# Attention stacks and shift placed by transfers between partitions, float32 probabilities in four column groups

## The diff under test

The stacks are no longer built by TensorE. The projection weights are permuted so that the first of each pair of heads lies in partitions 0 to 63 and the second in 64 to 127, and twelve transfers for each stack copy the parts to its rows. The shift (the negated maximum as two bf16 parts) becomes two more rows of the query stack, against rows of ones in the key stack, also filled by transfers. Each exponential is taken once, in float32. `values` now has the values as the stationary side and the float32 probabilities as the moving side, four heads in four column groups of 32; its result is head-major, is copied out once for each batch and transposed back by `heads_back`. In layer 1 the whole key-side bias is added by VectorE to both banks. In the last layer, the 16-row float32 `f3_in` matmuls become bf16 matmuls over 96 stacked rows, with 6 instead of 8 buffers between and `f3_in` three instead of four steps ahead.

```diff
+KS = NSEG * DH
+KX = KS + 2
-VW = 3 * (DH + 1)
+VW = 32
+        def query_rows(eng, g):
+            for n, part in enumerate(X_PARTS):
+                row = 64 * g + DH * n
+                eng.dma_start(qS[row:row + DH, :, :], qp[64 * g:64 * g + 64, part, :])\
+                   .then_inc(sem(f"q_stack_{g}"), 16)
...
-                    def query_stack(j):
-                        for n in range(3):
-                            last = pe.matmul(bank(6 + j % 2), W["sel_x"][:, n, j, :], qp[:, n, :],
-                                             start=n == 0, stop=n == 2)
...
+                    def values(w):
+                        b, jj = divmod(w, NK // 2)
+                        pe.wait_ge(*upto("p_ready", a, 2 * w + 2))
...
+                        for kt in range(2):
+                            for g in range(2 * HP):
+                                at = g % HP * 2 * S + kt * S
+                                last = pe.matmul(ps[32 * g:32 * g + VW, 6 + jj // 2, jj % 2 * S:(jj % 2 + 1) * S],
+                                                 vA[:, 2 * b + kt, 2 * HP * jj + g, :],
+                                                 pT[:, (2 * w + g // HP) % NPB, at:at + S],
+                                                 start=kt == 0, stop=kt == 1)
+                    def heads_back(s, b):
...
+                        for qt in range(2):
+                            for jj in range(NK // 2):
+                                at = b * S + qt * P
+                                last = pe.transpose(bank(s + qt)[:, jj * P:(jj + 1) * P], oT[:, jj, at:at + P],
+                                                    W["ident"][:])
...
-                            shift = nmT[:, b * S:(b + 1) * S].unsqueeze(1).to_broadcast([P, 2, S])
-                            pe.matmul(bank(s + hh_).rearrange("p (t k) -> p t k", t=2),
-                                      W["sel_m"][:, HP * j + hh_:HP * j + hh_ + 1].to_broadcast([P, P]), shift,
-                                      start=True, stop=False, skip_group_check=True)
...
-                                                 kS[row:row + KS, j, at:at + P],
-                                                 qS[row:row + KS, j, b * S:(b + 1) * S],
+                                                 kS[row:row + KX, j, at:at + P],
+                                                 qS[row:row + KX, j, b * S:(b + 1) * S],
...
-                        last = pe.matmul(bank(s), W["l3_w1"][32 * g:32 * g + HD3, ep * P:(ep + 1) * P],
-                                         qh3[32 * g:32 * g + HD3, a, :], start=True, stop=True)
+                        last = pe.matmul(bank(s), w1s[:, ep * P:(ep + 1) * P], st3[0:KS3, 4 * a + g, :],
+                                         start=True, stop=True)
...
-                        if HIGH_BY_ACT(a, v):
-                            if v >= NPB:
-                                act.wait_ge(*upto("pv", a, v - NPB + 1))
-                            act.activation(pH[:, v % NPB, :], scores, ACT.Exp)
                         act.activation(pT[:, v % NPB, :], scores, ACT.Exp).then_inc(sem("p_ready"), 1)
...
-                        dve.tensor_tensor(pL[:, v % NPB, :], pT[:, v % NPB, :], pH[:, v % NPB, :], ALU.subtract)\
-                           .then_inc(sem("p_low"), 1)
...
+                        both = ps[:, s:s + 2, :].rearrange("p g (t k) -> p g t k", t=2)
+                        full = bfull[:, 2 * b:2 * b + 2, :].unsqueeze(1).to_broadcast([P, HP, 2, S])
+                        dve.tensor_tensor(both, both, full, ALU.add).then_inc(sem("biased"), 1)
...
+                def stacks(a):
+                    sp.wait_ge(*upto("kp", a, 1))
+                    if a:
+                        sp.wait_ge(*upto("s2", a - 1, 2 * NK))
+                    key_rows(sp, 0)
+                    if a:
+                        key_rows(sp, 1)
+                    sp.wait_ge(*upto("qp", a, 1))
+                    query_rows(sp, 0)
+                    for b in range(NB):
+                        sp.wait_ge(*upto("nmT", a, b + 1))
+                        for g in range(HP):
+                            row = 64 * g + KS
+                            sp.dma_start(qS[row:row + 2, :, b * S:(b + 1) * S],
+                                         nmT[2 * NK * g:2 * NK * (g + 1), b * S:(b + 1) * S])\
+                                .then_inc(sem(f"shift_{b}"), 16)
...
+SLOTS = [("max", n) for n in range(NK + 2)] + [("shift", 0)] + [("max", n) for n in range(NK + 2, NK + 4)]
+for _n in range(NK + 4, 2 * NK):
+    SLOTS += [("max", _n), ("exp", _n - NK - 4)]
+SLOTS += [("exp", NK - 4), ("shift", 1)] + [("exp", _n) for _n in range(NK - 3, NK + 5)]
+SLOTS += [("back", 0)] + [("exp", _n) for _n in range(NK + 5, 2 * NK)]
-    "sel_x": ([P, 3, NK, P], "b"), "sel_y": ([P, 3, NK, P], "b"),
```

More of the change, by code:

```diff
@@ L77, in flamingo @@
         w2q = sb("w2q", [P, F0], bf16)
+        w1s = sb("w1s", [KS3, E3 * I3], bf16)
         wo3 = sb("wo3", [DK3, P])
@@ L95, in flamingo @@
         bfull = sb("bfull", [P, NT, S])
[L96 to L99, removed]
+        b1 = sb("b1", [P, (E0 + 1) * P])
+        b1q = b1[:, 0:NT * S].bitcast(bf16).rearrange("p (n t k) -> p n t k", n=2, t=NT)
+        wo_sum = b1[:].rearrange("p (e d) -> p e d", d=P)
         qS = sb("qS", [P, NK, T], bf16)
@@ L102, in flamingo @@
         kf = sb("kf", [P, T])
-        vf = sb("vf", [P, NT, D])
         qp = sb("qp", [P, 3, T], bf16)
[L107 to L111, removed]
+        kp = sb("kp", [P, 3, T], bf16)
+        vA = sb("vA", [P, NT, H, VW])
+        nm = sb("nm", [P, NT, HP, NK])
+        nmp = sb("nmp", [P, NT, HP, 2, NK], bf16)
         nmT = sb("nmT", [P, T], bf16)
-        osum = sb("osum", [P, NT, H, DH + 1])
         rc = sb("rc", [P, NT, H])
@@ L150, in flamingo @@
         gates3 = rl[:, 2, :].rearrange("p (n q g e) -> p n g q e", q=NEP, g=4, e=2)
-        qh3 = ex[:, 0:2, :]
+        qh3 = ex[:, 0, :]
+        rest3 = ex[:, 1, :]
+        st3 = qS
         sums3 = ex[:, 2:4, :]
         part3 = rl[:, 0:2, :]
-        f32_of = {name: t[:].rearrange("p j k -> p (j k)").bitcast(f32) for name, t in (("q", qS), ("k", kS))}
         hT_flat = hT[:].rearrange("p a c k -> p (a c k)")
         hid3 = [hT_flat[:, 2 * T * n:2 * T * (n + 1)] for n in range(4)]
[L157 to L163, removed]
+        hx = sb("hx", [P, 2, 2 * T])
+        hid3 += [hx[:, n, :] for n in range(2)]
+        gate3 = [b1[:, n * T:(n + 1) * T] for n in range(2)]
+        gate3 += [bfull[:].rearrange("p t k -> p (t k)")[:, n * T:(n + 1) * T] for n in range(2)]
+        gate3 += [m1f[:].rearrange("p t k -> p (t k)")[:, n * T:(n + 1) * T] for n in range(2)]
+        gate3 += [kf[:], acc[:].rearrange("p t d -> p (t d)")]
         gate_rows = nc.dram_tensor("f3_gate_rows", [P, T], f32).ap()
@@ L195, in slot_read, with key_rows @@
             kind, n = SLOTS[k]
-            return upto({"max": "max_ready", "shift": "nmT", "exp": "p_ready"}[kind], a, n + 1)
+            return upto({"max": "max_ready", "shift": "nmT", "exp": "p_ready", "back": "att_part"}[kind], a, n + 1)
+        def key_rows(eng, g):
+            for n, part in enumerate(Y_PARTS):
+                row = 64 * g + DH * n
+                eng.dma_start(kS[row:row + DH, :, :], kp[64 * g:64 * g + 64, part, :])\
+                   .then_inc(sem(f"k_stack_{g}"), 16)
+        def query_rows(eng, g):
+            for n, part in enumerate(X_PARTS):
+                row = 64 * g + DH * n
+                eng.dma_start(qS[row:row + DH, :, :], qp[64 * g:64 * g + 64, part, :])\
+                   .then_inc(sem(f"q_stack_{g}"), 16)
         turn_end = sem("turn_end")
@@ L216, in _ @@
             step = Chain(pool, sem("pool_step"))
[L217 to L220, removed]
+            step(pool.memset(mhalf[:], -0.5))
+            for row in (32, 96):
+                step(pool.memset(kS[row:row + 32, :, :], 1.0))
+            step(pool.memset(vA[:], 0.0))
+            pool.memset(vA[:, :, :, DH:DH + 1], 1.0)
             pool.wait_ge(sem("setup_loaded"), 16 * len(SETUP_WEIGHTS))
@@ L240, in biases @@
                 def biases():
-                    for side, parts, dst, adj in ((0, 2, b1q, W["adj_q"]), (1, 3, b1k, W["adj_k"])):
+                    for side, adj in ((0, W["adj_q"]), (1, W["adj_k"])):
                         pool.wait_ge(sem("masks_loaded"), 16 * (side + 1))
@@ L250, in biases @@
                             step(ins)
[L252 to L259, removed]
+                        if side == 0:
+                            step(pool.tensor_copy(b1q[:, 0], bfull[:]))
+                            step(pool.tensor_tensor(bfull[:], bfull[:], b1q[:, 0], ALU.subtract))
+                            step(pool.tensor_copy(b1q[:, 1], bfull[:]))
                     pool.engine_nop().then_inc(sem("l1_bias_ready"), 1)
@@ L379, in attention @@
                     L = f"l{a}_"
-                    pe.wait_ge(*upto("qp", a, 1))
```

(117 more changed lines are left out.)

195 lines of the change are left out of this document (76 added, 119 removed).

## What the kernel has to compute

```python
qh = qp.reshape(B, N, 16, 8); kh = kp.reshape(B, N, 16, 8)      # layer 0: relu projections
E = NORM * einsum('bqhd,bkhd->bhqk', qh, kh)
out = einsum('bhqk,bkhd->bqhd', softmax(E), vh)
# layer 1: + adj, mask of each batch, biases; output projection; layer 2: one shared mask
# layer 3 feed-forward: 8 sub-tokens of 16 columns, 16 experts of 64 hidden columns, the top 2 taken
h = x @ Wm + bm
t = h.reshape(-1, 16); w = softmax(t @ expert_emb); topw, topi = top_k(w, 2)
hmid = gelu(einsum('td,edi->tei', t, W1) + b1); eo = einsum('tei,eio->teo', hmid, W2) + b2
x = x + tanh(g) * (combine(eo, topi, topw).reshape(B, S, 128) @ Wo + bo)
```

## Where the time went without the edit

| | before |
|---|---|
| device time, median of 3 (lowest to highest) | 2125.42 us (2123.57 to 2126.74) |
| the profiled execution's own time | 2125.81 us |
| its span | 2124.0 us |
| TensorE busy / VectorE / ScalarE / GpSimd | 76% / 59% / 44% / 14% |
| mean granted TensorE clock | 0.799 of full speed |
| moved by DMA in the first fortieth of the span | 289 GB/s |
| second turn: layer 0 attention, first maximum to x updated | 591 to 638 us |
| second turn: layer 1 attention | 737 to 805 us |
| second turn: layer 2 attention | 857 to 910 us |
| last layer's gate rows written out, one transfer in the chain | 2.02 us |
| VectorE bias add of one bank in layer 1 | 0.70 us |
| a Gelu of 128 x 1024 on ScalarE | 1.11 us |

### Its profile

One profiled execution on the slowest core, in us unless ns is written; L12 is line 12 of the kernel. 1 busy time (PEld: TensorE's weight loads), 2 busy tenths in 40 slices (PEclk: granted clock), 3 DMA queues, 4 the chain that ended last, 5 costly groups with the idle time before them and its releaser, 6 DMA issues.

```text
span 2124.0 us, 26949 instructions
## 1 busy us (share of the span) xinstructions
PE 1619.3 (76%) x10628; PEld 809.8 (38%) x10628; DVE 1257.0 (59%) x2499; ACT 933.9 (44%) x1271; POOL 305.2 (14%) x245
## 2 busy tenths in 40 slices
PE   4778947786777993976777897489596789667958
PEld 3346323452235632344123643235312464324522
DVE  2786666544287576753448757574426766766442
ACT  0555444424364552622536535352253653445233
POOL 2060010001306002000122400200021420110003
PEclk9989968886597995987577998699557799778956
DMA  8000000001100000000200000000020000000001
GB/s 289 11 11 1 1 1 1 6 0 72 34 1 10 1 1 1 1 6 5 85 17 1 11 1 1 0 6 1 6 84 17 11 1 1 1 1 6 1 23 71
DMA packets 28972, 42.40 MB, mean 20 GB/s; under 512 B 3696, under 2 KB 18048, under 8 KB 28080
## 3 DMA queue, kind: packets, MB, share of 16 engines
q1 hardware_dynamic: 28832, 40.52, 5.6%
HBM read 38.41 MB, written 2.10 MB: 19 GB/s over the span
## 4 chain that ended last, share of the span: by engine, by line
PE 60%; DVE 24%; ACT 7%; issue 4%; DMA 2%; POOL 2%; SPq 1%; POOLq 0%; DVEq 0%; ACTq 0%
PE ps L514 5%; PE ps L683 5%; DVE nm L989 4%; PE ps L524 4%; PE ps L696 4%; PE ps L369 3%; PE ps L403 3%; PE ps L450 3%; PE ps L608 3%; PE ps L455 3%; DVE rl L1022 3%; PE ps L610 3%; PE ps L597 3%; PE ps L387 3%; DVE hT L1134 2%
## 5 line engine op out<-in xcount | busy, mean ns | idle before, releaser
L989 DVE TENSOR_REDUCE nm<-ps 128x4 f32<-128x1024 f32 x192 | 230.0, 1220 | 71.8 <-PE ps L408 71.5
L238 POOL TENSOR_TENSOR rstd<-vare,mhalf 128x4 f32<-128x4 f32 x40 | 40.4, 1011 | 1495.0 <-DVE vare L938 1457.2
L1022 DVE TENSOR_TENSOR rl<-hT,ex 128x1024 f16<-128x1024 f32 x192 | 232.2, 1219 | 26.1 <-ACT hT L784 25.0
L783 ACT ACTIVATE ex<-ps 128x1024 f16<-128x1024 f32 x164 | 168.1, 1025 | 103.8 <-DVE ps L1011 60.5
L784 ACT ACTIVATE hT<-ps 128x1024 f32<-128x1024 f32 x192 | 194.1, 1026 | 0.2
L1134 DVE SCALAR_TENSOR_TENSOR hT<-ex,rl 128x512 f32<-128x512 f32 x144 | 134.7, 956 | 73.4 <-ACT rl L804 73.3
L514 PE MATMUL ps<-w_l_wo,hT 128*128 128x128 f32 x1152 | 141.6, 284 | 33.1 <-DVE hT L1134 33.1
L514 PEld LDWEIGHTS ps<-w_l_wo,hT 128*128 128x128 f32 x1152 | 140.7, 201 | 49.9 <-DVE hT L1134 39.0
L450 PE MATMUL ps<-nmT,w_sel_m 128*128 128x512 bf16 x384 | 143.4, 402 | 11.2 <-DVE nm L989 6.9
L803 ACT ACTIVATE ex<-ps,l_exp_bias 128x512 f32<-128x512 f32 x144 | 100.9, 701 | 114.0 <-PE ps L524 73.9
L683 PE MATMUL ps<-ex,w_l_w 16*128 16x512 f32 x512 | 123.0, 1047 | 33.3 <-ACT hT L878 28.5
(11 more groups left out here) (285 smaller groups left out, 2830.0 us busy)
## 6 DMA issues: line engine op xcount, KB each, us to landing
b1k<-f_gate_rows SPq DMA_DIRECT2D x24, 256.0 KB
b1q<-f_gate_rows SPq DMA_DIRECT2D x16, 256.0 KB
bfull<-f_gate_rows SPq DMA_DIRECT2D x16, 256.0 KB
w_l_w<-in_l_w SPq DMA_DIRECT2D x3, 1024.0 KB
w_l_wo<-in_l_wo SPq DMA_DIRECT2D x1, 2304.0 KB
w_l_wi<-in_l_wi SPq DMA_DIRECT2D x1, 2304.0 KB
m<-in_mask_q SPq DMA_DIRECT2D x4, 512.0 KB, 3.5
m<-in_mask_k SPq DMA_DIRECT2D x4, 512.0 KB, 3.5
```

Source lines behind the costliest of these rows:

```text
L783: act.activation(pH[:, v % NPB, :], scores, ACT.Exp)
L989: dve.tensor_reduce(nm[:, 2 * b:2 * b + 2, HP * j:HP * j + HP].rearrange("p t g -> p g t"), ps[:, s:s + 2, :].rearrange("p g (t k) -> p g ...
L1022: dve.tensor_tensor(pL[:, v % NPB, :], pT[:, v % NPB, :], pH[:, v % NPB, :], ALU.subtract)\
```

## Timing with the edit

Change in run time: -4.2%.

| | before | after |
|---|---|---|
| device time, median of 4 (lowest to highest) | 2126.08 us (2123.57 to 2128.28) | 2036.59 us (2032.37 to 2042.08) |
| ratio to before, 95% interval | | 0.9581 (0.9553 to 0.9608) |
| profiled execution's own time, its span | 2125.81 us, 2124.0 us | 2038.84 us, 2037.0 us |
| mean granted TensorE clock | 0.799 | 0.771 |

What follows compares the result with a forecast made beforehand. VectorE was taken to bound the first attention, TensorE then both engines the second, TensorE at the lower clock the last layer. Gains of 20 us a turn, 80 over four turns, plus 5 once: 2125 - 85 = 2040 us, range 1975 to 2105.

Steps and rivals of the forecast that it cites:

- last layer's feed-forward: Last layer's expert steps: 10 us a turn gained with the clock up, nothing with it down; entered as a gain of 6.
- first attention with its wait: First attention of a turn, bound by VectorE: 47 us after 47, gain 0, with no delay for transfers.
- second: Second attention of a turn: about 56 us after 68, gain 12, with a 5 us delay for transfers included.
- third: Third attention of a turn: about 51 us after 53, gain 2, with a 5 us delay for transfers included.
- layer 0's feed-forward: Layer 0's feed-forward part: the prediction had no term for it.
- setup, once: Once per execution: 1.6 MB fewer of weights to load at 289 GB/s, a gain of 5 us.
- The transfers' wait: Stack transfers, 2.02 us to land, six issued one after another: about 5 us delay in each of the later two attentions.
- twelve exponentials behind the maxima: First attention: twelve exponentials, after the maxima alone and the slots with both kinds, take 12 to 20 us by the clock.
- the 10 us: Last layer: gain if the clock rises and ScalarE's two Gelus set the step in place of 3.89 us.
- ScalarE's two Gelus: Last layer's step with the clock up: set by these at 2.22 us, in place of 3.89.

## Afterwards

### Why the time was right while most of the steps behind it were not

**Main cause.** Most of the 89 us comes from the last layer's expert input matmuls, which became bf16 matmuls over 96 rows of the array. With these alone put back to float32 over 16 rows in four groups, the kernel took 2134.0 us against 2127.4 before (ratio 1.0021, 0.9994 to 1.0048), so the whole gain was gone. And most of it is the clock. With the new matmuls cut from 96 to 16 rows, nothing else changed, the kernel took 2118.8 us, 82 us more than with 96 rows; with float32 put back it took 97 more. The granted clock of the steps was 0.50 (1.2 GHz) with 16 rows and 0.98 (nearly 2.4 GHz) with 96, TensorE being busy in 20.00 of 20 us in both. The Trainium skill, "TensorE: Matmul & The Clock Gate", section "What's actually happening", says that the default state is throttled and that activity releases the throttle. These two runs, equally busy, show that busy time alone does not tell the clock.

By stages, the last layer's feed-forward part gives 74 of the 87 us by which the span fell. That is less than the 97 us of the run with float32 put back, because there this part takes 5.3 us a turn more than in the kernel before (82.3 against 77.0 us).

**Everything else adds up to little: 13 us.** The other parts lost most of what they gained, which the prediction's total hid. It said 2040 us, the median is 2036.6. By steps, in us for one turn (in brackets the attention's own time and the wait in front of it):

| step of the prediction | foretold | measured |
|---|---|---|
| first attention with its wait | 0 | +2.8 (-10.2 and +13.0) |
| second | -12 | -2.0 (-15.6 and +13.6) |
| third | -2 | +4.1 (-8.9 and +13.0) |
| last layer's feed-forward | -6 | -18.4 |
| layer 0's feed-forward | none | -10.2 |
| setup, once | -5 | +7 |

That the total came true is luck. Against the forecast the three attentions came out 18.9 us a turn worse and the two feed-forward parts 22.6 us better, which cancels to 15 us over four turns, and the setup came out 12 us worse.

**The transfers' wait: right kind, far too small.** It was foretold as 5 us in the later two attentions and none in the first, from one transfer's trip of 2.02 us and the issue of six. Measured were 13.0 to 13.6 us more in all three. The rate of the transfers was left out: twelve transfers of 64 KB passed at 67 GB/s in the changed kernel, 13.9 us from the parts to the first score. Each wrote only 8 partitions. With the same twelve, of the same size and pieces, written to 16 partitions, the wait was 7.8 us and the kernel took 1950.3 us instead of 2036.6. The Trainium skill, "DMA: Bandwidth & Descriptors", section "Why a DMA increments its semaphore by 16 and not by 1", states that a transfer uses the largest number of engines up to 16 that divides the slowest dimension of both sides, here 8 and then 16. The traces agree: the transfers passed at 67 GB/s with 8 partitions and at 129 GB/s with 16. The first attention had no term for the wait at all, though there the key stack's transfers lie ahead of the query stack's: that landing takes 13.16 us of the chain.

**The attentions' own time: in sum gained more than foretold.** Without the waits they gained 10.2, 15.6 and 8.9 us; the forecast, without its 5 us, was 0, 17 and 7, so most of the miss is in the first. For the twelve exponentials behind the maxima it took 12 to 20 us by the clock; in the second turn's first attention they took 13.2 us, the low side. There the values' eight float32 matmuls in four column groups took 1.00 us at the higher clock and 1.86 at the lower, and the lower one was seen only at their start: the stretch of the exponentials (604 to 628 us) had a granted clock of 0.83.

**The last layer: a third of the gain foretold.** The sum took 10 us a turn if the clock rose, 0 if not, and weighed them to 6. The clock rose, and the gain was 18.4. The step that was mis-sized is the 10 us, and it does not follow from the forecast's own terms: 2.22 us in place of 3.89 for one step (the output and the input matmuls of a pair of experts, L696 and L683) is 1.67 us, and the chain before (start us, us, what) has nine full steps one after another, which alone gives 15 us:

```profile
1035.84 1.86 PE ps L696 x8
1037.71 2.02 PE ps L683 x8
...
1068.80 2.02 PE ps L683 x8
1070.82 5.02 PE ps L696 x24
```

Measured were 16.1 us from the first output matmul to the end of the part. The length of the step was nearly right. It was set at ScalarE's two Gelus, 2.22 us; the chain after shows 0.99 + 1.01 us, with ScalarE busy in 18.72 of 20 us with 20 Gelus. The mean duration of one is 1.15 us after, so the records of Gelus back to back overlap, and the mean is not their rate. The part ahead of the first expert output matmul gave the other 2.3 us. With the input matmuls alone put back to float32 it took 23.5 us, as before (23.3), so this gain is theirs too and not that of the projection ahead of it, which took 2.09 us instead of 3.78.

**Layer 0's feed-forward: missed.** No step spoke of GpSimd, whose splits of the values and of the key-side bias, some 12 us a turn, lay beside this stage before and are gone after. The routing's small VectorE additions took up to 2.07 us before (128 x 32 elements) and 0.19 after, and the stage gained 10.2 us. With GpSimd's work alone put back the stage grew by 9.0 to 10.2 us in two turns and by 1.5 to 3.2 in the two others, where these additions met another GpSimd instruction, and the kernel took 2056.1 us. So this share of the gain is GpSimd's, 20 us in that run; the rest of the 41 us over four turns depends on timing, and was not isolated. The Trainium skill, "SBUF — State Buffer", section "SBUF: two separate sides", says that VectorE operations with two SBUF inputs and GpSimd share a port pair that one holds for a whole instruction while the other blocks. The trace agrees in part: two additions that meet GpSimd's 2.18 us subtraction take 2.22 us. But beside GpSimd's 3.64 us instruction that reads the integer mask from SBUF the same additions took 0.17 to 0.30 us, so not every GpSimd instruction that reads SBUF holds them up.

**Setup: wrong sign.** The 1.6 MB of selecting weights were in the group that is loaded behind, off the path, so that nothing was saved there. The path got new weight loads in the first group, whose landing ends at 31.6 instead of 28.9 us, and VectorE's split of the expert weights in front of its other setup work (start us, us, what):

```profile
34.40 0.61 DVE w1s L861
...
35.03 3.53 DVE bfull L862
...
38.59 3.00 DVE w1s L863
...
41.61 1.52 DVE bfull L864
...
43.16 0.76 DVE w1s L865
```

That is 9.5 us one after another, each released by nothing but VectorE itself. This is read from the chain alone; no run took the split out.

### What to carry to other kernels

A long stretch in which TensorE is always busy and the granted clock is 0.50 is worth a trial with more rows of the array in use, even if the number of columns does not shrink: 96 rows instead of 16 took 82 us off this kernel. Price many small transfers by the rate at which they pass, not by one trip, and look at how many partitions each writes: 8 or 16 made 13.9 or 7.8 us for the same bytes. Multiply the price of a step by the number of steps that the trace shows. A total that comes true proves no step of its sum; compare stage by stage.

### What the runs showed of the hardware that was not expected

- A fully busy TensorE ran at 0.50 for all of the steps with 16 rows, and at 0.98 with 96, with the same instructions and columns (20 us stretches of two runs).
- Transfers within SBUF in 1 KB pieces passed at 67 GB/s when each wrote 8 partitions, 122 and 129 GB/s when each wrote 16 (two runs).
- A VectorE addition of 128 x 32 elements took 0.19 us alone and up to 2.07 us beside GpSimd's subtractions, and 0.19 us beside its 3.64 us instruction on an integer mask.
